# Expert gates brought to all partitions by transfers instead of pick products

**Profile.** One profiled execution on the slowest core, in us unless ns is written; L12 is line 12 of the kernel. 1 busy time (PEld: TensorE's weight loads), 2 busy tenths in 40 slices (PEclk: granted clock), 3 DMA queues, 4 the chain that ended last, 5 costly groups with the idle time before them and its releaser, 6 DMA issues.

```text
span 621.9 us, 17384 instructions; the slowest of 8 cores (614.0 to 621.9 us)
## 1 busy us (share of the span) xinstructions
PE 531.4 (85%) x5072; PEld 353.8 (57%) x5072; DVE 519.5 (84%) x2545; ACT 419.5 (67%) x1082; POOL 170.4 (27%) x204
## 2 busy tenths in 40 slices
...
DMA packets 1770, 5.30 MB, mean 9 GB/s; under 512 B 162, under 2 KB 1038, under 8 KB 1548
## 3 DMA queue, kind: packets, MB, share of 16 engines
q1 hardware_dynamic: 1676, 4.18, 2.1%
...
## 4 chain that ended last, share of the span: by engine, by line
DVE 34%; PE 25%; issue 25%; ACT 12%; POOL 2%; DVEq 1%; DMA 1%; ACTq 0%; SPq 0%; POOLq 0%
DVE w_s L2086 12%; DVE m L2081 9%; PE ps_s L896 3%; PE ps_s L1180 2%; PE ps_s L779 2%; PE ps_vx L1093 2%; PE ps_y L1186 2%; DVE m L2069 2%; PE ps_y L913 1%; PE ps_y L807 1%; ACT e_s L1453 1%; PE ps_s L788 1%; ACT hrg L1375 1%; ACT hrg L1373 1%; DVE lnt L1822 1%
## 5 line engine op out<-in xcount | busy, mean ns | idle before, releaser
L2086 DVE MATCH_REPLACE8 w_s<-m,w_s 128x188 f32<-128x188 f32 x672 | 220.4, 336 | 0.2 <-issue 0.2
L2081 DVE MAX8 m<-w_s 128x8 f32<-128x188 f32 x576 | 168.4, 340 | 0.4 <-DVE m L2081 0.2
L1180 PE MATMUL ps_s<-still 128*128 128x256 bf16 x833 | 104.0, 280 | 0.0
L1652 POOL TENSOR_TENSOR hp<-hrg 128x376 f32<-128x376 f32 (+1 forms) x80 | 65.6, 831 | 96.4 <-ACT hrg L1375 92.1
L1180 PEld LDWEIGHTS ps_s<-still 128*128 128x128 bf16 x833 | 82.7, 101 | 14.1 <-issue 2.2
L1657 POOL TENSOR_TENSOR e_s<-e_s,w_s 128x564 f32<-128x564 f32 x31 | 42.8, 1382 | 109.9 <-ACT w_s L1465 109.9
L896 PE MATMUL ps_s<-hn1T,pack_up 128*128 128x376 f32 (+1 forms) x160 | 63.5, 485 | 3.2 <-ACT w_s L1443 1.7
L1338 ACT ACTIVATE e<-ps_s 128x992 f32<-128x992 f32 x64 | 62.9, 999 | 4.5 <-PE ps_y L811 3.8
L2086 DVE MATCH_VALUE_LOAD w_s<-m,w_s 128x8 f32 x672 | 51.5, 77 | 7.2 <-ACT e_s L1453 7.0
L1473 ACT COPY pt<-ps_u 128x380 f32<-128x380 f32 x64 | 30.2, 472 | 36.1 <-PE ps_u L1081 35.8
L1373 ACT ACTIVATE hrg<-ps_s,pack_down 128x376 f32<-128x376 f32 (+1 forms) x80 | 41.5, 518 | 14.3 <-PE ps_s L897 12.2
...
## 6 DMA issues: line engine op xcount, KB each, us to landing
...
hsum<-in_rows SPq DMA_DIRECT2D x1, 2.5 KB
```

The source lines that it names most:

```text
L1180: pe.matmul(bank(b)[:, 0:STAND_IN], still[:, 0:P], still[:], start=True, stop=True)
L1652: pool.tensor_tensor(hp[:, e % RING, c], hr[:, e % RING, c], hg[:, e % RING, c], ALU.mult).then_inc(*pool_f.step(f"hp{e}"))
L2081: dve.max(m8[:, k, t, :], w_s[:, k, t, :]).then_inc(*dve_t.step(f"k{k}r{r}m{t}"))
L2086: dve.match_replace(w_s[:, k, t, :], m8[:, k, t, :], w_s[:, k, t, :], NEG)\
```

**Timings so far.**

| what | before |
|---|---|
| three runs, us | 620.68, 622.08, 622.46; median 622.08 |
| profiled execution, us | 623.45 |
| span of the slowest core in it, us | 621.9 (cores 614.0 to 621.9) |
| PE / DVE / ACT / POOL busy, us | 531.4 / 519.5 / 419.5 / 170.4 |
| mean granted TensorE clock, cores | 0.863 to 0.881 |
| q1 transfers | 1676 packets, 4.18 MB, 2.1% of 16 engines' span |

**Task.**

```python
gate_logits = x @ gate_w + gate_b
topk_vals, topk_idx = jax.lax.top_k(gate_logits, K)          # K = 2 of E = 16
topk_w = jax.nn.softmax(topk_vals, axis=-1)
h = jax.nn.relu(jnp.einsum('bsh,ehf->bsef', x, w1) + b1)     # H = 64, F = 128
expert_out = jnp.einsum('bsef,efh->bseh', h, w2) + b2
sel = jnp.take_along_axis(expert_out, topk_idx[:, :, :, None], axis=2)
moe = jnp.sum(topk_w[..., None] * sel, axis=2)
```

**Change tried.** The gates' turned matrix becomes 16 rows in float32, and SyncE issues one transfer per expert and round that reads the row of e from one partition and writes it to all 128 (96 KB in the first two rounds, 192 KB in the other three, worked out from 128 x 188 or 376 x 4 bytes). GpSimd waits for it and for ScalarE's rectified up. The pick products, ScalarE's copies of the gate, the split into three parts, the pick matrix and the bfloat16 parts of b2 are gone; the ups go through four banks, and the gates' ring has 12 slots. The lists of all engines, and the numbers of search rounds in VectorE's gaps, are laid anew (two lines of either side are shown).

```diff
@@ -50,6 +50,7 @@
 RING = 4
+GATES = 12
@@ -172,10 +173,10 @@
-              + ["lg", "gm", "gi"] + ["gif", "gd", "e1", "e2", "g1p", "p1", "p2", "e1p", "e2p", "G", "G1", "Gr", "G2", "Gr2", "G3"])
+              + ["lg", "gm", "gi"] + ["gif", "gd", "e1", "e2", "g1p", "p1", "p2", "e1p", "e2p", "G"])
-ACT_EXPERTS = [x for e in range(E) for x in (f"relu{e}", f"gc{e}")]
+ACT_EXPERTS = [f"relu{e}" for e in range(E)]
@@ -217,98 +218,98 @@
...
-x:0.13 x:0.14 busy:0.9 rows:1.2 busy:0.1 x:0.15 busy:0.10 gT:1 busy:0.2 x:0.17 x:1.0 x:1.1 rows:1.3 moeT:0 x:1.2 x:1.3
-x:4.11 ffz1:1 x:4.12 busy:0.34 ffo:1 x:4.13 busy:0.14 ffT:1 x:4.14 val:2.0 x:4.15 busy:0.29 x:4.17 val:2.1 moeT:4
+x:4.2 x:4.3 busy:0.41 h3T:1 v1:2 x:4.4 x:4.5 route:1 x:4.6 x:4.7 ffz0:1 x:4.8 x:4.9 x:4.10 ffz1:1 x:4.11 x:4.12 x:4.13
+x:4.14 busy:0.1 ffo:1 busy:0.53 ffT:1 x:4.15 busy:0.92 val:2.0 x:4.17 val:2.1 moeT:4 idle:3.1 val:2.2 idle:3.90 hn2T:4
...
@@ -428,8 +427,8 @@
-        hrg = sb("hrg", [P, 2, RING, 2 * T])
-        hr, hg = hrg[:, 0], hrg[:, 1]
+        hr = sb("hr", [P, RING, 2 * T])
+        hg = sb("hg", [P, GATES, 2 * T])
@@ -449,15 +448,13 @@
-        gg = sb("gg", [TP, 3, 4, E])
-        g3 = sb("g3", [TP, 4, 3, E], BF16)
-        gT_room = sb("gT", [P, 2 * T], BF16)
-        gT = gT_room[0:3 * E]
+        gg = sb("gg", [TP, 4, E])
+        gT = sb("gT", [E, 2 * T])
-        c1, sq1 = (hrg[0:TP].rearrange("p a b c -> p (a b c)")[:, 512 * n:512 * n + 512]
+        c1, sq1 = (hr[0:TP].rearrange("p b c -> p (b c)")[:, 512 * n:512 * n + 512]
@@ -529,6 +525,8 @@
         loaded = {pack: sem(pack + "_loaded") for pack in PACKS}
         zeroed = sem("pool_zeroed")
+        gate_in = [sem(f"gates_in_{q}") for q in range(GATES)]
+        gate_uses = [len(range(q, E, GATES)) for q in range(GATES)]
         still_known = sem("vector_still_known")
         const_pool = sem("pool_constants")
         const_dve = sem("vector_constants")
@@ -630,6 +628,18 @@
             for i in range(1, PAIRS):
                 load_x(i)
+            for n in range(PAIRS + 1):
+                c = columns(n)
+                for e in range(E):
+                    if e == 0:
+                        sp.wait_ge(*act_f.of("gTc", n))
+                    if e >= GATES:
+                        sp.wait_ge(*pool_f.of(f"hp{e - GATES}", n))
+                    elif n:
+                        sp.wait_ge(*pool_f.of(f"hp{e + GATES if e + GATES < E else e}", n - 1))
+                    sp.dma_start(hg[:, e % GATES, c], gT[e:e + 1, c].unsqueeze(1).broadcast_to([1, P, c.stop - c.start]))\
+                      .then_inc(gate_in[e % GATES], 16)
+
             for i in range(PAIRS):
                 sp.wait_ge(*dve_c.of("ch11", i))
                 sp.dma_start(out[:, i], ffy[:, i]).then_inc(stored, 16)
@@ -769,7 +779,7 @@
                             pe.wait_ge(*act_w.of("centred", 0))
                         pe.wait_ge(*act_a.of("v0c", i))
                     if i and n < 2:
-                        pe.wait_ge(*act_f.of(("relu", "gc")[n] + f"{E - 1}", i))
+                        pe.wait_ge(*act_f.of(("relu13", "relu15")[n], i))
                     if n >= 2:
                         pe.wait_ge(*act_f.of(f"ex{n - 2}", i))
                     if i == 0 and n in ROWS_FIRST_NEED:
@@ -869,11 +879,9 @@
             def turned_gates(n):
-                pe.wait_ge(*dve_f.of("G3", n))
-                o = chain_bank(n)[:].bitcast(BF16)
+                pe.wait_ge(*dve_f.of("G", n))
                 for m, t, u in places(n):
-                    last = pe.transpose(o[0:3 * E, T * u + TP * t:T * u + TP * t + TP],
-                                        g3[:, m].rearrange("p s e -> p (s e)"), ident_b[0:TP, 0:TP])
+                    last = pe.transpose(chain_bank(n)[0:E, T * u + TP * t:T * u + TP * t + TP], gg[:, m], ident[0:TP, 0:TP])
                 last.then_inc(*pe_f.step("gT"))
             def experts(n):
@@ -886,15 +894,15 @@
                         pe.wait_ge(*act_f.of("gTc", n))
                         if n == 0:
                             pe.wait_ge(loaded["down"], 16)
+                            pe.wait_ge(loaded["b2"], 16)
                             pe.wait_ge(const_dve, DVE_CONSTANTS)
                         if i > 1:
                             pe.wait_ge(*act_s.of(f"sc{CHUNKS - 1}b", i - 1))
-                    if e >= 2:
-                        pe.wait_ge(*act_f.of(f"gc{e - 2}", n))
+                    if e >= RING:
+                        pe.wait_ge(*act_f.of(f"relu{e - RING}", n))
                     elif n == 1:
-                        pe.wait_ge(*act_f.of(f"gc{E - 2 + e}", 0))
-                    pe.matmul(bank(e % 2)[:, c], w1e[:, e, :], hn1T_room[:, c], start=True, stop=True)
-                    pe.matmul(bank(2 + e % 2)[:, c], pick[:, e, :], gT_room[:, c], start=True, stop=True)\
+                        pe.wait_ge(*act_f.of(f"relu{E - RING + e}", 0))
+                    pe.matmul(bank(e % RING)[:, c], w1e[:, e, :], hn1T_room[:, c], start=True, stop=True)\
                       .then_inc(*pe_f.step(f"z{e}"))
                 def down(e):
@@ -906,9 +914,7 @@
                             pe.wait_ge(*act_f.of("moec", 0))
                         elif i + 1 < PAIRS:
                             pe.wait_ge(*act_a.of("v0c", i + 1))
-                        for s in range(3):
-                            pe.matmul(ps_y[0:D, c], b2e[:, s, :], gT[:, c], start=(s == 0), stop=False,
-                                      skip_group_check=True)
+                        pe.matmul(ps_y[0:D, c], b2raw[0:E], gT[:, c], start=True, stop=False, skip_group_check=True)
                     r = D * (e % 2)
                     pe.matmul(ps_y[r:r + D, c], w2e[:, e, :], hp[:, e % RING, c], start=(e == 1), stop=(e >= E - 2),
                               skip_group_check=True).then_inc(*pe_f.step(f"o{e}"))
@@ -1361,7 +1367,9 @@
             def gTc(n):
                 act.wait_ge(*pe_f.of("gT", n))
-                act.copy(gT[:, columns(n)], chain_bank(n)[:].bitcast(BF16)[0:3 * E, columns(n)]).then_inc(*act_f.step("gTc"))
+                if n > 1:
+                    act.wait_ge(*pool_f.of(f"hp{E - 1}", n - 1))
+                act.copy(gT[:, columns(n)], chain_bank(n)[0:E, columns(n)]).then_inc(*act_f.step("gTc"))
             def expert(n, e):
@@ -1370,9 +1378,8 @@
                     act.wait_ge(*pe_f.of(f"z{e}", n))
                     if e >= RING:
                         act.wait_ge(*pool_f.of(f"hp{e - RING}", n))
-                    act.activation(hr[:, e % RING, c], bank(e % 2)[:, c], ACT.Relu, bias=b1e[:, e:e + 1])\
+                    act.activation(hr[:, e % RING, c], bank(e % RING)[:, c], ACT.Relu, bias=b1e[:, e:e + 1])\
                        .then_inc(*act_f.step(f"relu{e}"))
-                    act.copy(hg[:, e % RING, c], bank(2 + e % 2)[:, c]).then_inc(*act_f.step(f"gc{e}"))
             def hn2Tc(n):
@@ -1646,10 +1648,12 @@
             def expert(n, e):
                 c = columns(n)
-                pool.wait_ge(*act_f.of(f"gc{e}", n))
+                q = e % GATES
+                pool.wait_ge(*act_f.of(f"relu{e}", n))
+                pool.wait_ge(gate_in[q], 16 * (gate_uses[q] * n + e // GATES + 1))
                 if e >= RING:
                     pool.wait_ge(*pe_f.of(f"o{e - RING}", n))
-                pool.tensor_tensor(hp[:, e % RING, c], hr[:, e % RING, c], hg[:, e % RING, c], ALU.mult).then_inc(*pool_f.step(f"hp{e}"))
+                pool.tensor_tensor(hp[:, e % RING, c], hr[:, e % RING, c], hg[:, q, c], ALU.mult).then_inc(*pool_f.step(f"hp{e}"))
             def kept1(i, k):
@@ -1785,25 +1788,13 @@
-                elif part == 1:
+                else:
-                else:
-                    dve.wait_ge(loaded["b2"], 16)
-                    const(dve.tensor_copy(b2e[:, 0, :], b2raw[:]))
-                    dve.wait_ge(const_dve, const_count[0])
-                    const(dve.tensor_tensor(b2res[:, 0, :], b2raw[:], b2e[:, 0, :], ALU.subtract))
-                    dve.wait_ge(const_dve, const_count[0])
-                    const(dve.tensor_copy(b2e[:, 1, :], b2res[:, 0, :]))
-                    dve.wait_ge(const_dve, const_count[0])
-                    const(dve.tensor_tensor(b2res[:, 1, :], b2res[:, 0, :], b2e[:, 1, :], ALU.subtract))
-                    dve.wait_ge(const_dve, const_count[0])
-                    const(dve.tensor_copy(b2e[:, 2, :], b2res[:, 1, :]))
-                    dve.wait_ge(const_dve, const_count[0])
@@ -1996,22 +1987,7 @@
                        .then_inc(*dve_f.step(f"e{m + 1}p"))
                 fill()
                 dve.wait_ge(*dve_f.of("e2p", n))
-                dve.tensor_tensor(gg[:, 0, rows], ge[:, 2, rows], ge[:, 3, rows], ALU.add).then_inc(*dve_f.step("G"))
-                fill()
-                dve.wait_ge(*dve_f.of("G", n))
-                dve.tensor_copy(g3[:, rows, 0, :], gg[:, 0, rows]).then_inc(*dve_f.step("G1"))
-                fill()
```

(78 more changed lines are left out.)

75 lines of the change are left out of this document (36 added, 39 removed), and 12 rows, old and new, of the table FILLS.

**Forecast.** The prediction took VectorE to bound the kernel from 180 us on, with TensorE and ScalarE carrying the first two expert rounds before that. 622.1 - 6 (earlier search) - 3 (VectorE's split) = 613 us, 8 times in 10 between 603 and 635 us.

**Effect.** New time over old: 1.4118, so slower.

The changed kernel takes 878.32 us (median of 4 runs, 876.37 to 880.94) against 622.27 us for the kernel before in the same runs (4, 620.68 to 623.72): a ratio of 1.4118, 95% interval 1.4083 to 1.4153. It is 256.0 us slower.

What follows compares the result with a forecast made beforehand.

Steps and rivals of the forecast that it cites:

- The transfers would keep ahead of GpSimd: Gate transfers: at 310 GB/s, 96 KB need 0.3 us and 192 KB 0.6 us, under GpSimd's 0.6 us per 188-column product.
- The transfer's delay would be paid once a round: Behind each turned gate: a microsecond or two once a round, against the split's 1 us, about even and off VectorE.
- Rival: 128 reads of one partition share one way out: Gate transfers: at a sixteenth of 310 GB/s, 5 then 10 us each, kernel near 900 us; slower in any way 0.33.
- Its milder form: Gate transfers at a quarter of the rate: 1.2 and 2.5 us, rounds 10 to 25 us longer, kernel about 640 us.
- The work that goes: First two rounds: search starts 6 us earlier without copies and pick products; VectorE's split, 1 us a round, gives 3 us.
- The part from 180 us on is bound by VectorE: From 180 us on: VectorE busy 59.57 of 60 us, so the change can give back only VectorE's own work there.

**Why the prediction was wrong.**

The main cause of the slowdown is that every transfer reads its 128 copies of a gate row from one partition, and the way out of the on-chip memory, which that partition shares with three neighbours, gave about 27 GB/s: a row for 376 columns took 7.05 us and one for 188 columns 3.6 to 3.75 us, where GpSimd needs 1.0 and 0.6 us per expert. With the same transfers read from 128 partitions the kernel took 606.5 us in place of 878.3 us, against 622.3 us before.

The prediction was 613 us. Its steps:

- **The transfers would keep ahead of GpSimd, at 0.3 and 0.6 us each.** This step failed. The figure was the start-up's rate scaled to full engines, 310 GB/s. The start-up's loads come from the main memory and end in up to 128 partitions; a gate transfer reads all its copies in one partition. It ran at 27 GB/s, some 11 times slower. The Trainium skill's page "SBUF — State Buffer", section "Door 1: The DMA port swizzle (why `[64,N]` ≈ `[32,N]`)", gives each of 16 ports 27.2 GB/s and puts partitions 0 to 3 on one of them, 4 to 7 on another. By that page the changed transfer would take 192,512 / 27.2 GB/s = 7.1 us, an estimate. The traces here agree: 7.05 us from one partition, 7.7 us when the source was four neighbouring partitions (945.1 us for the kernel), 2.0 us when it was four partitions four apart (620.6 us).
- **The transfer's delay would be paid once a round, about even with the split it replaces.** This step failed with the first: GpSimd waited for gates in 71 of its 80 products, 357.9 us in all. All rounds from turned gates to last product took 417.6 us in place of 162.2 us, and that difference of 255.4 us is the whole slowdown of 256.0 us. The ring of 12 slots doesn't help, as no transfer can start before the gates of its round are there: SyncE's queue waited 320.2 us for turned gates, and its waits show none for a free slot. With 128 source partitions the step would have held: from ScalarE's copy of the turned gates to GpSimd's first product went 3.0 us in the first round of 376 columns, against 3.1 us before.
- **Rival: 128 reads of one partition share one way out.** This mechanism is what happened, with a way out that four neighbours share. It was given 5 and 10 us a transfer and a time near 900 us; measured were 3.6 and 7.05 us and 878 us. That the two times are so close is luck: rounds of 80 and 160 us add up to 640 us, where the rounds before took 162.2 us, and that makes some 1,100 us (an estimate) and not 900. The rate was put too low by a factor of 1.4, and the sum drawn from it was too small. Its milder form, 1.2 and 2.5 us a transfer for some 27 us more, is near what four source partitions four apart gave: 2.0 us, and 620.6 us against 606.5 us. The rival was held for less likely than the quick transfer, and no row of the kernel before had a transfer with a single source partition, so the trace of before could not decide it.
- **The work that goes (pick products, copies of the gate, the gates' split) is worth 9 us, 6 from the first rounds and 3 from VectorE.** Right in direction and too small. With the source limit out of the way the change saves 622.3 - 606.5 = 15.8 us. In the profiles of the two, ScalarE copies the turned gates of the third round (the first of 376 columns) at 176.1 in place of 184.6 us, 8.5 us of the gain. Of these, 2.6 us are there before the first round begins (77.5 in place of 80.0 us), which the prediction had no term for, and 5.9 us come from there on, where it counted 6. In the start-up one VectorE operation took 2.25 us beside GpSimd's last operation on the pick matrix, and 0.42 us without it; that the one held the other is not tested. The other 7 to 10 us come behind 176 us, from fewer steps and from the new orders, which no run here separates. VectorE's work fell from 519.5 to 510.4 us, ScalarE's from 419.5 to 400.1 us.
- **The part from 180 us on is bound by VectorE.** True of the kernel before for most of that time (59.6 and 54.6 of 60 us from 180 to 300 us), and of the one with 128 source partitions (58.2 and 59.0 us), but no longer of the changed one: VectorE was busy 505.6 of 874.8 us. Engine time given back is worth nothing when the chain of work that ends last moves to a new step, here SyncE's queue and the landings of its transfers, with 46% of it.

TensorE's granted clock fell too, on the slowest core from a mean of 0.86 to 0.73, and to 0.50 (1.2 GHz) between 120 and 180 us, where TensorE was busy for 36 of 60 us; the up product of 188 columns took 543 ns in place of 373 ns. That goes with the waits and explains little of the loss: the stretches between the rounds are about as long as before (62.3, 72.9 and 70.1 us against 59.2, 71.9 and 75.6 us), and with 128 source partitions the mean was 0.87 again.
